# Softmax over queries: 1024 instead of 512 queries with keys on partitions, and an earlier place for the extremes of x0

## What was changed

BLOCKS = 2: 8 tiles, 1024 queries, take the way with keys on partitions, in two blocks of 512 with 16 units each (32 units); 24 columns are left. The second block has its own query rows (in what was the scratch of the query scaling, which moves to `raw`) and its own bank for the sums. Up to two units follow a column. The sums of the first block are copied and turned while the second runs. On TensorE the product that turns x1, and those that broadcast the extremes of x0, come between the broadcasts of x0, before the last three and before the last two, instead of after all eight.

```diff
+BLOCKS = 2
+COLS = TILES - BLOCKS * GTILES
 UNIT_TILES = 2
 NU = TILES // UNIT_TILES
-UNITS_AFTER = ((1, 3, 5, 7, 8, 9, 11, 13, 15, 16, 17, 19, 21, 23, 24, 25),
-               (5, 7, 8, 9, 11, 12, 13, 15, 16, 17, 19, 20, 21, 23, 24, 25))
+UNITS_AFTER = ((1, 1, 1, 1, 1, 2, 1, 1, 2, 1, 1, 2, 1, 2, 1, 2, 1, 2, 1, 2, 1, 2, 2, 0),
+               (0, 0, 0, 0, 1, 2, 1, 2, 2, 1, 2, 2, 1, 2, 2, 1, 2, 2, 1, 2, 2, 2, 2, 0))
...
-        x1q = rt[0:2, 0, :]
+        x1q = (rt[0:2, 0, :], xd[0:2, :])
         x2t = rt[0:TILES, 1, 0:P]
-        qt = xd[0:2, :]
...
+        qt = raw[0:2, 2, :, TAPS - 1:]
...
-                    sp.dma_start(x1q, x_rows[1, 2:3, TOK // 2 - GT:TOK // 2].to_broadcast([2, GT])).then_inc(s_x2l, 16)
+                    for k in range(BLOCKS):
+                        at = TOK // 2 - (BLOCKS - k) * GT
+                        sp.dma_start(x1q[k], x_rows[1, 2:3, at:at + GT].to_broadcast([2, GT])).then_inc(s_x2l, 16)
...
-                    if b == 0:
-                        broadcast_x0()
-                    softmax_columns(b)
-
-            def broadcast_x0():
-
-
-                for c in range(NG):
-                    f, r = divmod(c, RC)
-                    if r == 0:
-                        pe.wait_ge(s_r3d, f + 1)
-                    if c >= 6:
-                        pe.wait_ge(s_x0d, c - 5)
-                    nc.tensor.matmul(seq(psum[:, c % 6, :]), ident[0:3 * RC, r:r + 1].to_broadcast([3 * RC, P]),
-                                     raw[0:3 * RC, f, :, TAPS - 1:], start=True, stop=True).then_inc(s_x0f, 1)
+                    for c in range(NG):
+                        if b == 0:
+                            broadcast_x0(c)
+                        if c == NG - 3:
+                            x1_columns(b)
+                        if c == NG - 2:
+                            extremes(b)
+                    x2_columns(b)
...
+                pe.wait_ge(s_x2l, b * (32 + 16 * BLOCKS) + (32 + 16 * BLOCKS))
...
             def scores(b, u):
 
+                block, unit = divmod(u, NU)
                 if u >= 2:
-                    pe.wait_ge(s_se, b * NU + (u - 1))
+                    pe.wait_ge(s_se, b * (BLOCKS * NU) + (u - 1))
                 for k in range(UNIT_TILES):
-                    j = UNIT_TILES * u + k
-                    last = nc.tensor.matmul(unit_banks(u)[:, k, :], keys[:, j * P:(j + 1) * P], x1q, start=True,
+                    j = UNIT_TILES * unit + k
+                    last = nc.tensor.matmul(unit_banks(u)[:, k, :], keys[:, j * P:(j + 1) * P], x1q[block], start=True,
                                             stop=True)
                 last.then_inc(s_sf, 1)
 
             def key_sums(b, u):
 
-                pe.wait_ge(s_se, b * NU + (u + 1))
+                block, unit = divmod(u, NU)
+                pe.wait_ge(s_se, b * (BLOCKS * NU) + (u + 1))
                 for k in range(UNIT_TILES):
-                    j = UNIT_TILES * u + k
-                    last = nc.tensor.matmul(psum[0:2, 5, :], x2c[:, j, :], drive[:, u % UNIT_BUFFERS, k, :],
+                    j = UNIT_TILES * unit + k
+                    last = nc.tensor.matmul(psum[0:2, (5, 3)[block], :], x2c[:, j, :], drive[:, u % UNIT_BUFFERS, k, :],
                                             start=(j == 0), stop=(j == TILES - 1))
                 last.then_inc(s_rd, 1)
+
+            def turn_sums(b, block):
+
+                pe.wait_ge(s_rc, b * BLOCKS + block + 1)
+                for m in range(GTILES):
+                    at = 2 * (GTILES * block + m)
+                    last = nc.tensor.matmul(psum[:, 4, at:at + 2], x1q[block][:, m * P:(m + 1) * P],
+                                            ident[0:2, 0:2], start=True, stop=True)
+                last.then_inc(s_rt4, 1)
 
             def last_tiles(b):
 
@@ -749,19 +773,17 @@
                     pe.wait_ge(s_yg, b * (NG * DK) + YG_CREDIT)
                 pe.wait_ge(s_x2c, b + 1)
                 pe.wait_ge(s_x0r, b * 32 + 32)
-                pe.wait_ge(s_q, b + 1)
+                pe.wait_ge(s_q, b * BLOCKS + BLOCKS)
                 scores(b, 0)
                 scores(b, 1)
                 pe.wait_ge(s_od, b * (NG * GTILES) + OUT_CREDIT)
-                for u in range(NU):
+                for u in range(BLOCKS * NU):
                     key_sums(b, u)
-                    if u + 2 < NU:
+                    if u + 2 < BLOCKS * NU:
                         scores(b, u + 2)
-                pe.wait_ge(s_rc, b + 1)
-                for m in range(GTILES):
-                    last = nc.tensor.matmul(psum[:, 4, 2 * m:2 * m + 2], x1q[:, m * P:(m + 1) * P], ident[0:2, 0:2],
-                                            start=True, stop=True)
-                last.then_inc(s_rt4, 1)
+                    if u == NU + 5:
+                        turn_sums(b, 0)
+                turn_sums(b, 1)
...
-                units = iter(range(NU))
+                units = iter(range(BLOCKS * NU))
...
-                    if i in UNITS_AFTER[b > 0]:
-                        exponentiate(b, next(units))
-                act.wait_ge(s_rd, b * NU + NU)
-                nc.scalar.activation(x1q, psum[0:2, 5, :], ACT.Copy).then_inc(s_rc, 1)
+                    for _ in range(UNITS_AFTER[b > 0][i]):
+                        u = next(units)
+                        exponentiate(b, u)
+                        if u == NU + 3:
+                            copy_sums(b, 0)
+                copy_sums(b, 1)
+
+            def copy_sums(b, block):
+
+                act.wait_ge(s_rd, b * (BLOCKS * NU) + NU * (block + 1))
+                nc.scalar.activation(x1q[block], psum[0:2, (5, 3)[block], :], ACT.Copy).then_inc(s_rc, 1)
...
-                    act.wait_ge(s_rd, b * NU + (u - UNIT_BUFFERS + 1))
+                    act.wait_ge(s_rd, b * (BLOCKS * NU) + (u - UNIT_BUFFERS + 1))
...
+                for k in range(BLOCKS):
+                    dve.wait_ge(s_qch, b * (1 + BLOCKS) + (k + 1))
+                    if k:
+                        dve.wait_ge(s_q, b * BLOCKS + k)
+                    nc.vector.tensor_scalar(qt, seq(x1q[k]), 0.0, qs[:, 1:2], ALU.max, ALU.mult).then_inc(s_qch, 1)
+                    dve.wait_ge(s_qch, b * (1 + BLOCKS) + (k + 2))
+                    nc.vector.scalar_tensor_tensor(out=seq(x1q[k]), in0=seq(x1q[k]), scalar=qs[:, 0:1], in1=qt,
+                                                   op0=ALU.mult, op1=ALU.add).then_inc(s_q, 1)
...
+                dve.wait_ge(s_rt4, b * BLOCKS + BLOCKS)
+                sums = psum[:, 4, 0:2 * BLOCKS * GTILES].rearrange("p (m i) -> p m i", i=2)
```

More of the change, by code:

```diff
@@ L168 @@
 OUT_TILE = 1
-COLS = TILES - GTILES
+BLOCKS = 2
+COLS = TILES - BLOCKS * GTILES
 UNIT_TILES = 2
 NU = TILES // UNIT_TILES
-UNITS_AFTER = ((1, 3, 5, 7, 8, 9, 11, 13, 15, 16, 17, 19, 21, 23, 24, 25),
-               (5, 7, 8, 9, 11, 12, 13, 15, 16, 17, 19, 20, 21, 23, 24, 25))
+UNITS_AFTER = ((1, 1, 1, 1, 1, 2, 1, 1, 2, 1, 1, 2, 1, 2, 1, 2, 1, 2, 1, 2, 1, 2, 2, 0),
+               (0, 0, 0, 0, 1, 2, 1, 2, 2, 1, 2, 2, 1, 2, 2, 1, 2, 2, 1, 2, 2, 2, 2, 0))
 UNIT_BUFFERS = 3
@@ L678, in ahead, with broadcast_x0 @@
                 if w == COLUMNS_PE:
-                    if b == 0:
-                        broadcast_x0()
-                    softmax_columns(b)
-            def broadcast_x0():
-                for c in range(NG):
-                    f, r = divmod(c, RC)
-                    if r == 0:
-                        pe.wait_ge(s_r3d, f + 1)
-                    if c >= 6:
-                        pe.wait_ge(s_x0d, c - 5)
-                    nc.tensor.matmul(seq(psum[:, c % 6, :]), ident[0:3 * RC, r:r + 1].to_broadcast([3 * RC, P]),
-                                     raw[0:3 * RC, f, :, TAPS - 1:], start=True, stop=True).then_inc(s_x0f, 1)
+                    for c in range(NG):
[6 more added lines that the diff above has]
+                    x2_columns(b)
+            def broadcast_x0(c):
+                f, r = divmod(c, RC)
+                if r == 0:
+                    pe.wait_ge(s_r3d, f + 1)
+                if c >= 6:
+                    pe.wait_ge(s_x0d, c - 5)
+                nc.tensor.matmul(seq(psum[:, c % 6, :]), ident[0:3 * RC, r:r + 1].to_broadcast([3 * RC, P]),
+                                 raw[0:3 * RC, f, :, TAPS - 1:], start=True, stop=True).then_inc(s_x0f, 1)
             def keep_busy(times, columns):
@@ L699, in keep_busy, with x1_columns @@
                     nc.tensor.matmul(psum[:, 7, 0:GT // 2], ident[:], columns, start=True, stop=True)
-            def softmax_columns(b):
+            def x1_columns(b):
                 pe.wait_ge(s_x1l, b * 64 + 64)
@@ L707, in softmax_columns, with extremes @@
                                  stop=True)
+            def extremes(b):
                 pe.wait_ge(s_ext, b + 1)
@@ L713, in softmax_columns, with x2_columns @@
                 last.then_inc(s_x1f, 1)
-                pe.wait_ge(s_x2l, b * 48 + 48)
+            def x2_columns(b):
```

(18 more changed lines are left out.)

## The computation

```python
xf = group_norm(x).reshape(b, 4096, 256)
x0 = xf @ w1 + b1;  x1 = xf @ w2 + b2;  x2 = xf @ w3 + b3       # (b, 4096) each
sim = x0[:, :, None] * x1[:, None, :]
sm = softmax(sim, axis=1)                                        # over the keys n
feats = einsum("bn,bnm->bm", x2, sm)                             # one value per query m
x = x + sigmoid(feats).reshape(b, 64, 64, 1) * group_norm(x)
x = x + mamba_block(group_norm(x))                               # layer 1
```

## The kernel as it stood

| | before |
|---|---|
| median of 3 runs | 2145.9 us (2137.1 to 2148.51) |
| profiled execution | 2138.51 us, span 2136.6 us on the slowest core |
| busy, whole span | VectorE 94%, GpSimd 83%, TensorE 78%, ScalarE 70% |
| softmax of the first batch, first to last column on ScalarE | 64.55 to 187.4 us |
| softmax of the second batch, likewise | 1098.56 to 1228.1 us |
| granted TensorE clock, 1182 to 1185 us | 0.50 |
| granted TensorE clock, 1197 to 1200 us | 1.00 |
| 140 to 160 us: TensorE, VectorE, ScalarE busy, of 20 us | 13.63, 19.48, 19.63 us |

### Its profile

One profiled execution on the slowest core, in us unless ns is written; L12 is line 12 of the kernel. 1 busy time (PEld: TensorE's weight loads), 2 busy tenths in 40 slices (PEclk: granted clock), 3 DMA queues, 4 the chain that ended last, 5 costly groups with the idle time before them and its releaser, 6 DMA issues.

```text
span 2136.6 us, 22980 instructions; the slowest of 8 cores (2126.0 to 2136.6 us)
## 1 busy us (share of the span) xinstructions
PE 1660.3 (78%) x7464; PEld 1065.7 (50%) x7464; DVE 1997.9 (94%) x1891; ACT 1488.5 (70%) x2237; POOL 1780.3 (83%) x792
## 2 busy tenths in 40 slices
PE   7876887878787878786766777787878797878755
PEld 3213455655555555555541144464646564655545
DVE  3799699999999999999789978999999999999997
ACT  3895567676767676868769927677676867676843
POOL 3003499999999999998969939999999999999995
PEclk8566998999898999898786789999999999989878
DMA  5000355555655555559730006555565655565653
GB/s 139 22 0 0 90 162 168 165 172 164 169 167 165 159 174 167 176 160 199 186 121 10 0 2 174 163 166 168 163 178 164 172 167 169 163 177 162 174 164 90
DMA packets 171025, 296.52 MB, mean 139 GB/s; under 512 B 20288, under 2 KB 38272, under 8 KB 170132
## 3 DMA queue, kind: packets, MB, share of 16 engines
q1 hardware_dynamic: 170904, 295.04, 48.0%
HBM read 285.43 MB, written 9.54 MB: 138 GB/s over the span
## 4 chain that ended last, share of the span: by engine, by line
DVE 40%; issue 25%; POOL 13%; PE 9%; ACT 8%; DMA 3%; SPq 1%; DVEq 0%; POOLq 0%; ACTq 0%
DVE psum L1755 9%; POOL drive L1487 8%; DVE psum L1782 7%; DVE prod L1782 6%; DVE arena L1618 5%; DVE prod L1764 5%; ACT arena L1211 4%; POOL prod L1476 3%; DVE prod L1790 3%; PE psum L998 3%; DMA arena<-bc_rows 2%; PE psum L673 1%; DVE prod L1762 1%; ACT psum L1393 1%; POOL xT L1527 1%
## 5 line engine op out<-in xcount | busy, mean ns | idle before, releaser
L1487 POOL TENSOR_TENSOR drive<-arena 128x1024 f32<-128x1024 f32 x512 | 1197.4, 2368 | 30.9 <-DMA arena<-bc_rows 18.8
L1393 ACT ACTIVATE psum<-arena,amat 128x512 f32<-128x512 f32 x1024 | 665.5, 683 | 343.5 <-DVE prod L1764 231.1
L998 PE MATMUL psum<-ident,prod 128*128 128x128 f32 x4096 | 581.1, 298 | 304.1 <-DVE prod L1764 188.6
L998 PEld LDWEIGHTS psum<-ident,prod 128*128 128x128 f32 x4096 | 509.3, 154 | 464.5 <-DVE prod L1764 295.9
L1755 DVE TENSOR_TENSOR_SCAN psum<-psum,drive 128x512 f32<-128x512 f32 x464 | 540.6, 1211 | 12.7 <-POOL drive L1487 8.4
L1476 POOL TENSOR_TENSOR prod<-prod,arena 128x1024 f32<-128x1024 f32 x176 | 415.5, 2361 | 38.6 <-DVE prod L1782 35.9
L1782 DVE TENSOR_TENSOR_SCAN prod<-psum,drive 128x1024 f32<-128x1024 f32 x176 | 401.5, 2281 | 4.7 <-ACT psum L1393 4.3
L1618 DVE CUSTOM_DVE_ANT_0 arena<-arena 128x4096 f32<-128x4096 f32 x56 | 249.1, 4493 | 7.3 <-ACT arena L1211 7.3
L1782 DVE TENSOR_TENSOR_SCAN psum<-psum,drive 128x1024 f32<-128x1024 f32 x104 | 237.7, 2285 | 13.7 <-ACT psum L1393 12.1
L890 PE MATMUL psum<-raw,cdiag 128*128 128x512 f32 x448 | 217.6, 614 | 0.0
L1211 ACT ACTIVATE arena<-arena,nm,x1c 128x4096 f32<-128x4096 f32 x56 | 212.4, 3795 | 5.4 <-DVE num L1618 5.0
(11 more groups left out here) (177 smaller groups left out, 1874.2 us busy)
## 6 DMA issues: line engine op xcount, KB each, us to landing
arena<-bc_rows SPq DMA_DIRECT2D x1024, 256.0 KB, 4.0
arena<-x SPq DMA_DIRECT2D x32, 256.0 KB, 9.1
out<-osb SPq DMA_DIRECT2D x32, 256.0 KB, 4.2
arena<-x_rows SPq DMA_DIRECT2D x6, 1024.0 KB, 6.1
win<-win_t SPq DMA_DIRECT2D x1, 1024.0 KB, 11.2
bc_rows<-arena SPq DMA_DIRECT2D x16, 64.0 KB, 3.1
wout<-wout_t SPq DMA_DIRECT2D x1, 512.0 KB, 5.2
wx<-wxp SPq DMA_DIRECT2D x1, 256.0 KB, 8.2
```

The source lines that it names most:

```text
L998: last = nc.tensor.matmul(ybank[:, kk, m * P:(m + 1) * P], prod[:, w % SLOTS, kk, m * P:(m + 1) * P], ident[:], start=False, stop=(w % NS ...
L1393: nc.scalar.activation(hbank[:, w % 2, kk, :], dt_sb[:, q, k, :], ACT.Exp, scale=amat[:, k, s:s + 1]).then_inc(s_da, 1)
L1487: nc.gpsimd.tensor_tensor(drive[:, (n * PAIRS + w) % DRIVES, :, :], u_sb[:, q, 2 * half:2 * half + 2, :], b_sb[:, w % 4:w % 4 + 1, :].to_b ...
```

## Measured

Change in run time: +2.5%.

The changed kernel takes 2193.23 us (median of 4 runs, 2185.53 to 2211.16), the kernel before 2141.74 us on the same chip: a ratio of 1.025, 95% interval 1.0178 to 1.0322. It is slower by about 52 us. Medians are of all executions; ratios leave out the few in which one die ran over 1% longer than the other at a lower clock.

The account below looks back on a forecast made before the run. TensorE was to bind, with 32 units at a mean 4.4 us, 141 us per softmax: +17 us in the first batch, +38 in the second, less 3 for extremes and tail, +52 us, giving 2195 us (2160 to 2235).

Parts of the forecast that it names:

- columns and units trade evenly on ScalarE: Softmax of both batches: four columns fewer against 16 more units, 15.2 us against 15.2 us, ScalarE staying at 121 us.
- VectorE's slack is of no use: Softmax of both batches: VectorE gets about 17 us of slack, which nothing there uses.
- a unit takes 3.72 us at the full clock and 7.22 at half: TensorE in both softmaxes: time from one unit's start to the next; 32 units need 119 us at full clock.
- in the second batch the key sums cannot start before the last output tile has left the banks: Second batch's softmax: key sums wait until the last output tile leaves the banks at 1129.6 us; this wait stays.
- the second softmax was to end 17 us later: Second batch: 32 units end at about 1245 us against 1228.2 us before, at the full clock throughout.
- the mean of the two clock levels is 4.4 us per unit in both batches: TensorE in both softmaxes: 4.4 us per unit between full and half clock, 141 us for 32; second batch +38 us.
- the first batch's 32 units run from the offsets on, 64 + 141 us: First softmax: ends at about 205 us instead of 187.5 us, +17 us.
- the rival in which TensorE holds the full clock and the first batch gains 5 us: Both softmaxes: gapless TensorE, second batch's late start mostly hidden, about 2143 us; chance of within 0.5%: 0.05.
- the extremes and the tail give back 3 us: Mainly first batch: earlier extremes and shorter tail, at best 3 to 5 us back, counted as 3 us less.

## Looking back

### Why the prediction was right, and where its parts were off

The prediction was slower, 2195 us in a range of 2160 to 2235; the kernel took 2193.2. The main cause, as it said, is TensorE: with a second block of 512 queries, 32 units are more than it can do beside 24 columns in the time that the softmax took before. With the second block and its units taken back, and only the new place of the extremes left, the kernel ran as before (ratio 0.9992). With ScalarE's work on the units cut by 42% (1.02 to 0.59 us each) next to nothing moved (2184.6 us, where the changed kernel's runs lie between 2185.5 and 2211.2 us; the second softmax 161.6 us against 160.7). With TensorE's scores halved and ScalarE's work kept, ScalarE's waits for scores in the first softmax fell on the slowest core from 24.7 to 3.1 us, and the kernel to 2157.9 us, two thirds of the way back; the span of the median core fell all the way, to 2134.3 us against 2133.9 before the change.

That the forecast of +52 us met the measured +52 is luck in the size: its terms were off both ways. Point by point:

- That columns and units trade evenly on ScalarE (15.2 us against 15.2) and that VectorE's slack is of no use: right in effect. (The row behind the 0.95 us per unit gives 1.005 us for one activation; about 0.1 us of it overlaps the next one, which in the changed kernel starts 0.92 us after it, 69.75 to 70.67 us.) VectorE's idle time in the first softmax went to 42.3 us on the slowest core, all of it behind ScalarE, which waited for TensorE.
- That a unit takes 3.72 us at the full clock and 7.22 at half: right, 3.72 (1200.47 to 1204.19) and 7.21 (73.06 to 80.27) after the change. TensorE was busy for 100 of 100 us in the middle of the second softmax.
- That in the second batch the key sums cannot start before the last output tile has left the banks: right, TensorE idled 17.0 us there as it had idled 18.4 before. At the full clock throughout the second softmax was to end 17 us later; the best core lost 17.6 (154.9 against 137.3, the median of before). This part of the loss needs no half clock. No run took the wait away.
- That the mean of the two clock levels is 4.4 us per unit in both batches: this size was off. The second softmax grew by 23 us in the median and by 32 at most, not 38: once TensorE had unbroken work, the clock reached 1.00 after one to five units and mostly stayed. That is a mean of about 3.9 us per unit (3.72 plus a 32nd of the 5.8 us between the median and the best core).
- That the first batch's 32 units run from the offsets on, 64 + 141 us: two errors that partly cancel. The first key sums start some 10 us after the offsets (on core 3 the offsets are at 64.3 us, the key sums run from 74.3 to 194.9), and a unit takes less than 4.4 us, 3.8 on that core and 4.2 on the slowest. The first softmax grew by 9 us in the median and 23 at most, where 17 was forecast. The 9 us come with little half clock, so the rival in which TensorE holds the full clock and the first batch gains 5 us fails too: with ten extra products that brought the clock to 1.00 before the first key sums, seven cores took 138.4 to 141.6 us for it, of which some 6.5 us went to the extra products; before the change it was 128.2.
- That the extremes and the tail give back 3 us: off as well. The kernel with the extremes alone moved showed no gain; the 1.57 us wait for the offsets went, and 1.28 us of extra waits for the last two broadcasts came.
- Not foreseen: what parts the cores. The time is that of the slowest; the median core lost 39.6 us, the slowest 52.4. First, the clock stays at half for one to six units at the start of a run, differently on each core; on the slowest core this made the first softmax 151.6 us where the best had 136.1. Second, behind the turn of the first block's sums, in the middle of the run, the clock fell to half on three cores in the second batch and cost them 8 to 15 us. With the turn moved to the end this was gone on all eight, the second softmax fell to 154.5 us and the kernel's ratio from 1.025 to 1.0117. Third, in the second batch's layer 1 four cores (2, 3, 4, 5) ran long stretches at a clock of 0.81 and needed 914.6 to 918.9 us for it, where the other four needed 900.7 to 902.0.
- This third thing is there without the change. The profile of the kernel before has it too, on cores 6 and 7 from 1952 us on (a late and short stretch, so they needed 905.3 and 905.9 us for that stage, where the median core needed 903.1), and in 11 of 26 executions of that kernel two neighbouring cores had a lower mean clock, as in 3 of 4 of the changed one. What brings it on stays open, and so does whether the change makes it more frequent. But about 12 of the 52 us between the two profiled executions lie in it.

From the slowest core before (core 1) to the slowest after (core 2) it adds up so: first softmax 151.6 us instead of 128.2 (+23), second 154.9 instead of 135.1 (+20), layer 1 of the second batch 915.2 instead of 903.3 (+12), and the rest 3 us less, which gives the 52.4 us of the spans. The softmaxes thus gave 43 us, where 55 were forecast.

### What to carry to other kernels

Before work is moved from a full engine to one with slack, count the receiving engine's work per piece at both levels of its clock, in the rows where it works without a gap: here 32 pieces at 3.72 us had to fit a softmax of 123 us, of which the second batch gave only the last 99, and the sum said no before any clock question arose. Add what comes before the first piece and behind the last one; here the first batch spent 10 us before its first key sums. Slack that is read from a busy share at half clock is not simply slack at full clock, nor is it safe to assume the full clock for a mix of products that has not run yet. And when a time is that of the slowest of eight cores, compare the cores stage by stage: an effect that strikes a few cores at random is paid in full. Look for it in the kernel before, too, before it is put down to the change.

### What the runs showed of the hardware

- Less work made TensorE slower. With the key sums halved (1.87 us of them to 3.78 us of scores, at half clock) the granted clock stayed at 0.50 through 160 us without idle time, on all eight cores alike; with the whole key sums (3.57 to 3.78 us) it rose to 1.00 after one to six units and mostly stayed there. The Trainium skill, "TensorE: Matmul & The Clock Gate", section "What's actually happening", says that "the default state is throttled, and activity releases the throttle"; this trace shows that being busy, as the profile counts it, is not by itself that activity.
- The clock can fall without a gap. Eight products of 2 rows by 2 columns (0.94 us) between scores and key sums were followed, with no idle time in between, by three to six units at or near half clock on 9 of 24 cores in the second batches of three kernels, and by nothing on the others. In the kernel before the clock also stood at 0.50 behind waits of only 0.20 and 0.66 us (core 1, 1148.59 and 1166.51 us).
- There is a third level, 0.81. It held for stretches of up to 82 us without a break in layer 1 (core 3 of the changed kernel, 1530 to 1612 us), on two cores of a die while the other two stayed at 1.00 (cores 0 to 3 from 1585 to 1610 us: 1.00, 1.00, 0.81, 0.81), and it came in pairs: 2 and 3, 4 and 5, and 6 and 7 in the kernel before. Such a core needed 12 to 16 us more for a stage of 903 us in the changed kernel, and hardly more than its neighbours where it began only at 1952 us (905.3 and 905.9, against 905.0 on core 5, which had none). The Trainium skill, "TensorE: Matmul & The Clock Gate", section "Seeing it yourself", describes a peak-current limit of 13/16 (0.8125) of the clock; the level agrees, but it says that the limit takes the whole die, and here it took half of one.
